# A routed low-rank product: turning G with 32x32 block transposes and block moves in place of TensorE transposes

### What does this kernel compute?

```python
# x (8, 256, 1024), ids (8,), A (8, 1024, 16), B (8, 16, 1024), gate_w (1024, 8), expert_w (8, 1024, 1024)
Bx  = einsum('bni,bri->bnr', x, B[ids])
h   = einsum('bnr,bor->bno', Bx, A[ids])            # the adapter's output, rank 16
gate_logits = einsum('bsh,he->bse', h, gate_w)
top_vals, top_idx = top_k(gate_logits, 2)
w_e = einsum('bsk,bske->bse', softmax(top_vals), one_hot(top_idx, 8))
out = x + einsum('bseo,bse->bso', einsum('bsh,eho->bseo', h, expert_w), w_e)
```

### What was edited?

G is turned without TensorE. A VectorE instruction transposes each 32x32 block of G (128 partitions x 256 columns) in place within its position, into a new double buffer G_blocks. The blocks then have to change places: 16 ScalarE copies per batch, each of 32 partitions x (2 x 32) columns, move them to GT. The transposes of G on TensorE and the copy from PSUM are gone. The next use of the PSUM bank waits for the first routing step of two batches earlier in place of the copy to GT.

```diff
-ROUTE_OPS = 15
+ROUTE_OPS = 16
+MOVES = 16
...
+        G_blocks = [sb(f"G_blocks{q}", [P, J, QUADS, Q]) for q in range(2)]
...
             def copy_GT(b):
-                act.wait_ge(GT_done, b + 1)
-                nc.scalar.copy(GT[:, b, :], ps_B[b % 2][:, 0:S]).then_inc(GT_copied, 1)
+                act.wait_ge(routed, b * ROUTE_OPS + ROUTE_OPS)
+                rows = GT[:, b, :].rearrange("p (j s t) -> p j s t", j=J, s=QUADS)
+                for tokens in range(QUADS):
+                    for experts in range(QUADS):
+                        nc.scalar.copy(rows[experts * Q:(experts + 1) * Q, :, tokens, :],
+                                       G_blocks[b % 2][tokens * Q:(tokens + 1) * Q, :, experts, :]).then_inc(GT_copied, 1)
...
                 step(last)
+                steps_done()
+                if b >= 2:
+                    dve.wait_ge(GT_copied, (b - 1) * MOVES)
+                step(nc.vector.transpose(G_blocks[q][:].rearrange("p j s t -> p (j s t)"),
+                                         G[q][:].rearrange("p j e r -> p (j e r)")))
...
                 if b >= 2:
-                    pe.wait_ge(GT_copied, b - 1)
+                    pe.wait_ge(routed, (b - 2) * ROUTE_OPS + 1)
...
-            def g_transposes(b):
-                q = b % 2
-                pe.wait_ge(routed, b * ROUTE_OPS + ROUTE_OPS)
-                for j in range(J):
-                    last = nc.tensor.transpose(ps_B[q][:, j * P:(j + 1) * P],
-                                               G[q][:, j, :, :].rearrange("p e r -> p (e r)"), ident[:])
-                last.then_inc(GT_done, 1)
...
                 if v == EARLY:
-                    pe.wait_ge(GT_copied, NB)
+                    pe.wait_ge(GT_copied, NB * MOVES)
...
-                if b is not None:
-                    g_transposes(b)
...
                     if v == 0:
-                        pe.wait_ge(GT_copied, EARLY)
+                        pe.wait_ge(GT_copied, EARLY * MOVES)
```

More of the change, by code:

```diff
@@ L116, in adaln_ffn @@
         exp_done = sem("exp_done")
-        GT_done = sem("GT_done")
         GT_copied = sem("GT_copied")
```

### Where does the old version spend its time?

The page is one execution under the profiler, slowest core; times in us unless marked ns, Lnnn a source line. Parts: engine busy times, 40 slices in busy tenths (PEclk is TensorE's granted clock), DMA queues, the critical chain, the costliest instruction groups (busy, mean ns, idle before and its releaser), DMA issues.

```text
span 168.6 us, 1814 instructions
## 1 busy us (share of the span) xinstructions
PE 159.2 (94%) x586; PEld 84.9 (50%) x586; DVE 85.4 (51%) x243; ACT 58.2 (34%) x110; POOL 5.6 (3%) x30
## 2 busy tenths in 40 slices
PE   5799999999999999999999999799999999879991
PEld 5246444634444444444444464354646464658880
DVE  0030060061939393939393925996309630867773
ACT  1100000566070707060606262076006560873320
POOL 4000000101010101010100000000000000000000
PEclk9999999999999999999999999999999999999999
DMA  4999999999999999999999993883200311019876
GB/s 124 378 401 420 435 418 431 406 431 416 424 428 412 426 418 422 424 414 428 414 428 418 420 420 120 274 328 124 100 28 0 124 69 55 0 48 386 350 323 264
DMA packets 9657, 52.05 MB, mean 309 GB/s; under 512 B 1328, under 2 KB 1584, under 8 KB 4784
## 3 DMA queue, kind: packets, MB, share of 16 engines
q1 hardware_dynamic: 7776, 47.19, 69.0%
q10 hardware_dynamic: 1872, 4.76, 7.1%
HBM read 43.55 MB, written 8.39 MB: 308 GB/s over the span
## 4 chain that ended last, share of the span: by engine, by line
PE 85%; DMA 4%; DVE 4%; ACT 3%; issue 1%; ACTq 1%
PE ps_P L464 62%; PE ps_X L511 10%; PE ps_B L477 5%; PE ps_B L511 4%; DMA A_T<-A_dram 4%; DVE M_sb L138 2%; ACT M_sb L138 1%; ACT M_now L269 1%; PE ps_B L486 1%; PE ps_X L530 1%; PE ps_X L522 1%; PE ps_B L494 1%; DVE x_keep L423 1%; ACT M_sb L133 1%; ACTq L266 0%
## 5 line engine op out<-in xcount | busy, mean ns | idle before, releaser
L464 PE MATMUL ps_P<-W_sb,A_T 128*128 128x512 f32 x256 | 115.8, 601 | 1.5 <-DMA A_T<-A_dram 1.5
L464 PEld LDWEIGHTS ps_P<-W_sb,A_T 128*128 128x128 f32 x256 | 47.5, 192 | 56.1 <-issue 51.9
L133 DVE COPY M_sb<-ps_P 32x512 f32<-32x512 f32 x29 | 19.9, 686 | 19.5 <-PE ps_P L464 19.1
L133 ACT COPY M_sb<-ps_P 32x512 f32<-32x512 f32 x35 | 20.2, 576 | 17.1 <-PE ps_P L464 16.7
L138 DVE COPY M_sb<-ps_P 16x512 f32<-16x512 f32 x31 | 21.2, 685 | 9.1 <-ACT M_sb L133 8.7
L511 PE MATMUL ps_X<-GT,M_now 128*128 128x256 f32 x80 | 19.3, 384 | 2.5 <-ACT M_now L269 1.3
L138 ACT COPY M_sb<-ps_P 16x512 f32<-16x512 f32 x33 | 19.0, 576 | 2.8 <-DVE x_keep L423 2.4
L511 PEld LDWEIGHTS ps_X<-GT,M_now 128*128 128x128 f32 x80 | 14.9, 190 | 7.0 <-issue 3.0
L423 DVE TENSOR_TENSOR x_keep<-x_keep,ps_X 128x512 f32<-128x512 f32 x20 | 13.5, 686 | 7.5 <-PE ps_X L511 7.4
L367 DVE TENSOR_REDUCE Bx<-ps_B 128x48 f32<-128x192 f32 x8 | 2.9, 357 | 25.2 <-PE ps_B L486 25.2
L262 ACT COPY GT<-ps_B 128x256 f32<-128x256 f32 x8 | 3.0, 372 | 34.1 <-PE ps_B L494 28.8
(11 more groups left out here) (42 smaller groups left out, 49.6 us busy)
## 6 DMA issues: line engine op xcount, KB each, us to landing
W_sb<-W_dram SPq DMA_DIRECT2D x30, 1024.0 KB, 18.8
x_keep<-x_dram SPq DMA_DIRECT2D x8, 1024.0 KB, 23.7
out_dram<-x_keep ACTq DMA_DIRECT2D x8, 512.0 KB, 2.6
out_dram<-x_keep SPq DMA_DIRECT2D x7, 512.0 KB, 2.8
W_sb<-W_dram SPq DMA_DIRECT2D x3, 512.0 KB, 7.5
W_sb<-W_dram SPq DMA_DIRECT2D x2, 256.0 KB, 3.8
B_sb<-B_rows_dram SPq DMA_DIRECT2D x1, 512.0 KB, 12.9
BT_sb<-B_cols_dram SPq DMA_DIRECT2D x1, 512.0 KB, 13.6
```

The costliest lines, as they stand in the source:

```text
L133: return copy(M_sb[Q * i:Q * i + Q, blk * NA + 2 * j + odd_adapter, :], ps_P[Q * j:Q * j + Q, n, :])
L464: ins = nc.tensor.matmul(ps_P[:, n, :], A_T[step % 2][:, kk, :], W_sb[slot][:, k, :], start=(kk == 0), stop=(kk == K - 1))
```

### What were the times without the change?

| | |
|---|---|
| time, median of 3 runs | 170.34 us (170.28 to 170.63) |
| the profiled execution, its span | 170.37 us, 168.6 us |
| PE, DVE, ACT busy | 159.2, 85.4, 58.2 us (94%, 51%, 34%) |
| weight products (L464) | 115.8 us of PE |
| chain that ended last, PE's share | 85%, of it 62% at L464 |
| granted TensorE clock | full speed in all 40 slices |
| window 48.70 to 57.40: PE, DVE, ACT busy | 8.70, 5.39, 3.44 us of 8.70 |
| copies of BxT of two batches in a row begin | 56.28 and 64.78 us |

### What happened to the run time?

The edit cost 2.2% of the run time.

The changed kernel takes 174.44 us (174.32 to 174.58) against 170.33 us for the kernel before on the same chip: a ratio of 1.0225 (1.0194 to 1.0255), so 4.1 us or about 2% slower. The profiled execution's span goes from 168.6 to 172.7 us, the same 4.1 us.

A forecast was written before the change was run, and what follows sets the result against it. The prediction took TensorE to bound the kernel, at 8.50 us per step with a batch. Its terms, -2.5 us saved, +5 us of stalls and +0.5 us in step 11, gave 3 us more: 173.3 us, range 168.4 to 176.5 us.

The forecast's parts named there:

- ScalarE's order closes a loop from batch to batch: ScalarE per batch: its fixed order makes a loop of 9.2 us, against 8.2 us that TensorE then needs.
- The cost of one move: ScalarE's block moves: about 0.25 us for 64 columns, without overlap, so 16 moves take about 4.2 us.
- The loop and the stalls: ScalarE's loop of 9.2 us stalls TensorE about 1 us per batch, less in the last: 4.5 to 5.5 us.
- the first batch's lag: First batch: its lag hides in the 1.2 us between the BxT copy's end and TensorE's use of it.
- What TensorE saves: TensorE without the two transposes of G: 0.31 us a batch in eight steps, 2.5 us in all.
- Step 11: VectorE's block transpose delays the additions that TensorE waits for once in step 11, by about 0.5 us.
- The time on the other side: If moves overlap at 0.18 to 0.2 us, the loop fits in 8.2 us: about 168.5 us; chance of faster 0.26.

### Why was the prediction right, and which term was off?

**Main cause, forecast and shown: ScalarE's order closes a loop from batch to batch.** The 16 block moves of a batch stand in ScalarE's queue ahead of the copy of the next batch's BxT, and they can't begin before VectorE has routed and transposed the present one. A step so lasts 9.29 us (the turns of BxT on TensorE at 49.28, 58.57, 67.86 us and on) where TensorE's own work is 8.29 us. From the first to the last of the eight batches the waits cost 5.4 us: the stretch takes 65.10 us against 61.25 us before, 3.85 us more, though TensorE's work in it got 1.5 us shorter. Two runs that open the loop show it: with the moves one step later, the same instructions, the kernel took 170.09 us, and with half of the moves left out in the same order it took 169.96 us, against 174.44 us as changed. ScalarE was never full: 50% busy over the span, and 6.76 us of a looped step's 9.30.

**The cost of one move: right.** The prediction estimated 0.25 us for 64 columns from an exponential of 2 columns and from longer copies, and said that moves which change partitions don't overlap. The trace has 0.242 us for one and 4.24 us for 16, 0.265 us apart. The Trainium skill (VectorE: DVE Perf Modes, section "The TRN2 errata — SBUF-src ops pay a fixed extra latency per instruction") gives ScalarE from SBUF to SBUF 224 cycles at 1.2 GHz plus one per column. Worked out from that table, an estimate for 64 columns is 240 ns; the trace agrees with its 242 ns.

**The loop and the stalls: right.** Forecast were a loop of 9.2 us and 4.5 to 5.5 us of stalls, less in the last batch; measured were 9.29 us and 5.4 us: 1.0 us in each of five batches, 0.05 us in the last, and 0.3 us for the first batch's lag, which was forecast to hide wholly (8.59 us from its turn of BxT to the next, against 8.29). ScalarE did not take the ready BxT copy ahead of its moves: TensorE's product began at 54.80 us and, by the distance of 1.22 us seen with the moves one step later, was ready for the copy by about 56.0 us (an estimate), but the copy began at 58.15, behind the last move. The Trainium skill (PSUM — Partial Sum Buffer, section "Engine vs sequencer instructions") calls ScalarE's queue strictly first in, first out, and the trace agrees.

**What TensorE saves: mis-sized, and the main reason why 173.3 us was forecast and 174.4 us came.** The prediction took the time from the start of the turns of G to the start of the next product, 0.31 us, times eight, 2.5 us. But instructions on TensorE overlap with their neighbours. The part of the step that holds them, from the turn of BxT to the product of x, went from 5.68 us (57.89 to 63.57) to 5.46 us (40.69 to 46.15): 0.22 us. And the eighth batch's share falls in step 11, where TensorE waits for VectorE's additions whatever it does. So 7 x 0.215, 1.5 us in place of 2.5. Forecast was -2.5 + 5 + 0.5, 3 us more; measured terms are -1.5 + 5.4 + 0.45, about 4.3 us, less 0.2 us by which the first loads happened to come earlier: 4.1 us. The best arrangement of the same instructions confirms the size: it ran 1.6 us under the kernel before, 168.64 against 170.22 us, with a step of 8.29 us in place of 8.50.

**Step 11: right.** VectorE's block transpose (0.45 us) delays the additions; TensorE's second output starts 7.40 us after the turn of BxT, against 6.95. Half a microsecond was forecast.

**The time on the other side: wrong.** The prediction said that if the moves were short enough for the loop to fit, the kernel would take about 168.5 us. With half of the moves left out it took 169.96 us, and with the moves one step later 170.09 us. Two things were wrong in the 168.5: the saving on TensorE is 1.5 us and not 2.5, and a second wait, which the prediction did not have, lay behind the first. The block transpose pushes VectorE's M pieces 0.5 us back, and in steps 6, 8 and 10 TensorE needs the PSUM bank that they leave: 0.3 us each, 0.9 us together. Shown by a run: with the block transpose behind the M pieces as well, this wait and the 0.45 us of step 11 were gone and the kernel took 168.64 us. That this is near 168.5 is luck, since another order of work gave it. In the changed kernel this wait hides: at step 6 VectorE's pieces end at 56.66 us and hold TensorE until 56.77, which puts its turn of BxT at 58.57, and ScalarE's copy ends at 58.52. The two paths are equal there to 0.05 us, and VectorE's is that late because its routing waits 0.55 us for the exponential, which ScalarE, itself late, has behind its M pieces.

**Work put back on a waiting engine.** With TensorE's turns of G put back as extra work the changed kernel took 175.16 us, 0.7 us more; with the moves one step later the same work cost 0.8 us. These times alone do not tell the two apart; the traces do. In a step set by ScalarE's loop TensorE's wait for BxT shrank from 0.78 to 0.60 us and the step grew by 0.04 us; with the loop opened, a step without another wait grew by 0.21 us. So where ScalarE's loop set the step, nearly all of what the change took from TensorE was worth nothing. The Trainium skill (TensorE: Matmul & The Clock Gate, section "Part 4: PE-mode transpose") gives about 275 ns for a 128x128 transpose in bf16 within a kernel. The float32 ones here show 272 ns each, and yet the two of a batch cost the step only 0.21 to 0.22 us.

### What carries over to other kernels?

When work moves to an engine with room on average, don't add up its busy time; write down its instructions in program order, with the waits between them, from one use of a buffer to the next, and compare that loop with the bottleneck's step. If the loop is longer, place the work that nobody needs yet behind the work that the bottleneck waits for: here that alone was worth 4.35 us, and the block transpose placed by the same rule 1.4 us more. Count what leaves the bottleneck by the distance between its neighbours before and after, not by the instructions' own durations, and after one wait is opened look for the next: a wait that ties with it isn't seen until then.

### What did the runs show of the hardware?

- Two 128x128 float32 transposes on TensorE between other matrix products cost the step 0.21 to 0.22 us, though each shows 272 ns and the pair stands as 0.38 us in the timeline: so they overlap with their neighbours. The distance of 8.50 us between two turns of BxT in the kernel before, of 8.29 us with them gone and of 8.50 us with them put back shows it.
- A ScalarE move of 64 columns is nearly all fixed cost: 242 ns for one of 32 partitions, 0.265 us from one start to the next, where an exponential of 2 columns took 203 ns and a copy of 256 columns of 128 partitions from PSUM 372 ns. Sixteen such moves carry no more than that one copy did and take 4.24 us.
- The start of the kernel varies by half a microsecond between profiled executions with the same instructions there: the first turn of BxT stood at 40.6 to 41.2 us, by when a first load came. TensorE's second group of weight products, which waits for it, began at 8.54 us before, 8.34 us as changed and 8.81 us as changed with the turns of G put back; the first turn of BxT followed 32.3 to 32.4 us later in all three.
